# Products of a tile of ones in two idle stretches of a transformer block's prologue

## The edit

GpSimd makes the tile of ones `ones_r` as its first instruction (it was VectorE's sixth memset). TensorE multiplies this tile by itself 56 times before its first product, and 64 times between the qkv products of the first sequence and the gate products. The results go to columns 384 to 511 of PSUM bank 7, which nothing reads at that time. The wait for `s_xv[0]` now also stands ahead of the second stretch.

```diff
         @block.gpsimd
         def _(pool):
+            nc.gpsimd.memset(ones_r[:, :].bitcast(F32), 1.0).then_inc(s_ones, 1)
             nc.gpsimd.memset(ident[:, :], 0.0).then_inc(s_ident0, 1)
...
         @block.tensor
         def _(pe):
 
+            def keep_clock(bank, count):
+
+                for _ in range(count):
+                    nc.tensor.matmul(psum[:, bank, 3 * P:4 * P], ones_r[:, :], ones_r[:, :], start=True, stop=True)
+
+            pe.wait_ge(s_ones, 1)
+            keep_clock(7, 56)
             pe.wait_ge(s_silu, 1)
             pe.wait_ge(s_modraw, 32)
...
             qkv(0, 0)
             pe.wait_ge(s_mod, 2)
             qkv(0, 1)
+            pe.wait_ge(s_xv[0], 3)
+            keep_clock(7, 64)
             for i, kind in enumerate((2, 5)):
                 last = mod_product(psum[0:SEQS, 6 + i, 0:H], lambda k, rows: silu[0:rows, k, :],
                                    lambda k, rows: raw_mod[0:rows, k, kind * H:(kind + 1) * H])
...
             nc.vector.memset(b2_rows[:, :].bitcast(F32), 0.0)
-            nc.vector.memset(ones_r[:, :].bitcast(F32), 1.0)
             nc.vector.memset(table_in[:, :], 0.0)
```

More of the change, by code:

```diff
@@ L176, in ln_bank @@
             return (4, 5, 3) if which else (6, 7, 4) if isinstance(n, int) and n == 0 else (6, 7, 6)
-        s_const = sem("constants_made")
+        s_const, s_ones = sem("constants_made"), sem("ones_ready")
         s_ident0, s_ident = sem("identity_zeroed"), sem("identity_ready")
```

## What the kernel has to compute

```python
mod = jax.nn.swish(c) @ w_mod + b_mod
sh_msa, sc_msa, g_msa, sh_mlp, sc_mlp, g_mlp = jnp.split(mod, 6, axis=1)
xn = _ln(x) * (1 + sc_msa[:, None, :]) + sh_msa[:, None, :]
qkv = xn @ w_qkv + b_qkv
...
q = _ln(q, g_q)
k = _ln(k, g_k)
attn = jax.nn.softmax(jnp.einsum('bhqd,bhkd->bhqk', q, k) * HD ** (-0.5), axis=-1)
o = jnp.einsum('bhqk,bhkd->bhqd', attn, v)
o = o.transpose(0, 2, 1, 3).reshape(B, N, H) @ w_proj + b_proj
x = x + g_msa[:, None, :] * o
xn2 = _ln(x) * (1 + sc_mlp[:, None, :]) + sh_mlp[:, None, :]
h = jax.nn.gelu(xn2 @ w1 + b1, approximate=True)
x = x + g_mlp[:, None, :] * (h @ w2 + b2)
```

## Baseline

| | us |
|---|---|
| median of 3 runs | 366.87 (363.86 to 368.96) |
| span of the profiled execution | 362.6 |
| TensorE busy | 319.7 (88%) |
| VectorE busy | 275.5 (76%) |
| ScalarE busy | 201.0 (55%) |
| first product of TensorE starts | 8.93 |
| first stack transpose starts | 45.13 |

### Profiler output for the unedited kernel

How to read it: one execution, slowest core, us unless ns; L and a number is a source line. 1 busy time by engine, 2 the same in 40 slices (tenths; PEclk the granted TensorE clock), 3 DMA queues, 4 the chain that set the end, 5 groups by cost and what they waited for, 6 DMA issues and landing times.

```text
span 362.6 us, 8201 instructions
## 1 busy us (share of the span) xinstructions
PE 319.7 (88%) x2796; PEld 281.6 (78%) x2796; DVE 275.5 (76%) x776; ACT 201.0 (55%) x326; POOL 71.3 (20%) x156
## 2 busy tenths in 40 slices
PE   0879169937999999999999999999999999879895
PEld 0878056826699969995999599959995999469895
DVE  7696985777789788879887988798879876535522
ACT  1056238335666865686567656774777477733331
POOL 1026010061017001700071007100710071000000
PEclk9999758976999999999999999999999999987999
DMA  6990002001200220012001200120101010100010
GB/s 164 259 343 32 1 3 83 2 0 36 65 3 1 61 74 3 0 59 73 0 0 47 83 0 0 32 98 0 49 0 52 2 49 3 52 2 0 0 51 33
DMA packets 12510, 16.43 MB, mean 45 GB/s; under 512 B 1490, under 2 KB 11190, under 8 KB 12483
## 3 DMA queue, kind: packets, MB, share of 16 engines
q1 hardware_dynamic: 12482, 16.08, 15.2%
HBM read 13.69 MB, written 2.38 MB: 44 GB/s over the span
## 4 chain that ended last, share of the span: by engine, by line
PE 69%; DVE 3%; issue 2%; ACT 1%; DVEq 0%; ACTq 0%
PE psum L249 30%; PE psum L532 16%; PE psum L489 7%; PE psum L476 5%; PE psum L457 4%; PE psum L433 2%; PE psum L647 2%; PE psum L502 2%; DVE arena L1049 1%; PE psum L528 1%; ACT arena L722 0%; DVE xs_lo_mlp L914 0%; ACT arena L763 0%; PE psum L503 0%; DVE arena L1011 0%
## 5 line engine op out<-in xcount | busy, mean ns | idle before, releaser
L763 ACT ACTIVATE arena<-psum 128x1024 f32<-128x1024 f32 x64 | 61.7, 1024 | 9.0 <-PE psum L476 8.2
L778 ACT ACTIVATE arena<-psum 128x512 f32<-128x512 f32 (+1 forms) x40 | 22.1, 553 | 50.3 <-PE psum L249 50.2
L370 POOL TENSOR_TENSOR arena<-arena,gain 128x288 f32<-128x288 f32 x16 | 12.2, 761 | 192.0 <-DVE arena L967 192.0
L1041 DVE TENSOR_TENSOR hid_lo<-arena,hid_hi 128x512 fp32r<-128x512 f32 (+1 forms) x40 | 25.7, 643 | 30.0 <-ACT hid_hi L778 30.0
L457 PE MATMUL psum<-ident_r,qk_stack 128*128 128x128 f32 x256 | 29.8, 264 | 17.9 <-DVE qk_stack L978 12.0
L532 PE MATMUL psum<-w_hi,hid_hi 128*128 128x288 f32 x144 | 44.9, 312 | 0.0
L532 PE MATMUL psum<-w_lo,hid_hi 128*128 128x288 f32 x144 | 42.8, 297 | 0.0
L457 PEld LDWEIGHTS psum<-ident_r,qk_stack 128*128 128x128 f32 x256 | 27.1, 150 | 20.2 <-ACT gate_rows L801 8.4
L532 PE MATMUL psum<-w_hi,hid_lo 128*128 128x288 f32 x144 | 42.7, 297 | 0.0
L489 PE MATMUL psum<-arena,v_ext 128*32 128x256 f32 x512 | 34.5, 387 | 0.3 <-ACT arena L763 0.3
L476 PE MATMUL psum<-qT,kT 55*128 55x256 f32 x256 | 29.4, 330 | 2.7 <-DVE arena L1049 1.4
(11 more groups left out here) (142 smaller groups left out, 793.2 us busy)
## 6 DMA issues: line engine op xcount, KB each, us to landing
x_ln<-in_x SPq DMA_DIRECT2D x8, 288.0 KB, 2.9
arena<-in_x SPq DMA_DIRECT2D x8, 288.0 KB, 3.0
out<-arena SPq DMA_DIRECT2D x8, 288.0 KB, 2.2
arena<-in_w_mod SPq DMA_DIRECT2D x1, 1296.0 KB, 12.5
arena<-in_w SPq DMA_DIRECT2D x1, 1296.0 KB
arena<-in_w SPq DMA_DIRECT2D x1, 1152.0 KB
arena<-gate_scratch SPq DMA_DIRECT2D x8, 144.0 KB, 3.5
gate<-gate_scratch SPq DMA_DIRECT2D x8, 144.0 KB, 3.0
```

The costliest lines, as they stand in the source:

```text
L370: nc.gpsimd.tensor_tensor(q_gained[:, t, :].rearrange("p (h d) -> p h d", d=HD), qk_norm[:, t, 0:H].rearrange("p (h d) -> p h d", d=HD), g ...
L763: nc.scalar.activation(prob[:, u % 4, :].rearrange("p (c n) -> p c n", c=2), psum[:, score_bank(u):score_bank(u) + 2, :], ACT.Exp).then_in ...
L778: last = nc.scalar.activation(dst[:, i % 2, 0:n], psum[:, hidden_bank[i % 2], 0:n], ACT.Gelu_apprx_tanh)
L1041: nc.vector.tensor_tensor(hid_lo[:, i % 2, 0:n], hidden[:, i % 2, 0:n], hid_hi[:, i % 2, 0:n], ALU.subtract).then_inc(s_hs, 1)
```

## Timing with the edit

New time over old: 1.0056, so slower.

| | before | after |
|---|---|---|
| median of 20 runs, us | 366.59 (363.79 to 369.07) | 367.86 (364.96 to 370.11) |
| ratio to before | 1 | 1.0056, 95% interval 1.0030 to 1.0083 |
| span of the profiled execution, us | 362.6 | 365.9 |
| ScalarE starts to round w1, us | 25.61 | 26.64 |
| VectorE's split of w2, us | 31.77 to 37.91 | 32.43 to 38.93 |

What follows compares the result with a forecast made beforehand. The prediction took VectorE, not TensorE, to set the pace where the first stretch acts. Nothing for the first fill and 0.45 x 1.2, some 0.5 us, gained by the second gave 366.2 us, between 363.6 and 368.6 us.

Steps and rivals of the forecast that it cites:

- The first fill costs nothing, 8.6 us at most: Prologue start: 56 products at up to 0.15 us take 8.6 us at most, while TensorE waits for the load until 8.93 us.
- Warm products before 34 us buy nothing: First stretch: VectorE's split of w2, 31.77 to 37.91 us, keeps everything behind it waiting, whenever the qkv products end.
- 64 products take 4 to 7 us, the gate products end by 44.3 us: Second stretch: fill, then 3.08 us of gate products, ending between 41.5 and 44.3 us, leaving 1 to 3.5 us idle.
- VectorE sets the pace, so late work of TensorE is covered: Prologue: VectorE sets the pace where the first stretch acts, and covers most transpose groups behind the second.
- The rival that the prediction priced at 368.4 us: Fill runs long or gate products miss ScalarE's copy at 43.86 us; everything behind moves about 1.5 us; no chance given.
- 45 in 100 that the clock holds through the transposes, worth 1.2 us: Behind the second fill: full clock on the last two transpose groups and first scores saves about 1.2 us, weighted some 0.5 us.

## Looking back

### Why the prediction was wrong

It forecast 366.2 us, slightly faster than before, as a sum of nothing for the first fill and 0.5 us of gain for the second. The kernel went the other way, to 367.86 us in the median of 20 runs, ratio 1.0056 (1.0030 to 1.0083).

**The main cause.** The first fill's unrolled instructions make the load of w1, the first MLP weight, land about 1 us late. With the change ScalarE starts to round w1 at 26.64 in place of 25.61 us. GpSimd's split of w1 is then 1.02 us late, VectorE's split of w2 (the second) ends 2.72 us after it as before, and the first scores come 1.06 us late. In the profiled run the other 2.2 us of the 3.3 us at the end come in the first two passes, where TensorE's full clock returns later (near 60.8 in place of 57.5 us, and near 95 in place of 88 us). That it is the instructions and not the products is shown by changing only how the fill is issued: with both fills and 28 products in the first, unrolled, the kernel was at 1.0039 of before (1.0005 to 1.0073) and w1 late; with the same 28 from a hardware loop it was at 0.9951 (0.9918 to 0.9984) and w1 in time.

What carries the delay is argued. One packet of 0.02 MB on an instruction queue went from the stretch 23 to 24 us to 20 to 21 us, and in eight traces w1 was late exactly where this packet lay ahead of 21 us. That it is TensorE's fetch follows from its moving with TensorE's instructions alone; that it delays w1 by taking a turn on one DMA engine is argued from its size and time. The traces don't tell the engine, and with the loop the packet also lay in the load of w1, at 22 to 23 us, without delaying it. The Trainium skill, "Runtime: NRT & Kernel Launch", "Instruction fetch mechanics", says that an engine's instruction store is refilled in blocks of 16 KiB through a DMA queue of its sequencer's own, and that crossing a block boundary is mostly hidden. The traces agree with the block (0.02 MB in one packet); if this fetch is what delayed w1, it was not hidden here.

**"The first fill costs nothing, 8.6 us at most."** This step failed, twice. It took the duration of a transpose (1.23 us for 8) for that of a product of ones; the product took 0.218 us, so 56 took 12.21 us and the modulation columns began at 12.99 in place of 8.93 us. The mis-sized duration was not what cost: with the fill halved, over at 7.22 us, and VectorE no longer waiting for the modulation, the kernel was still slower (367.86 us beside 366.34 us). What the step put at nothing without a reason were the instructions, and they brought the 1 us.

**"Warm products before 34 us buy nothing."** Not tested, for there were none: the first fill's products took 0.218 us each to the end, and the qkv products from 27.92 us ran at the slow pace of 0.24 us each until 33.5 us, where before the change they were at 0.13 us from 30.2 us on. With their later start this put the second fill at 36.09 us, 1.9 us behind where the gate products had begun.

**"64 products take 4 to 7 us, the gate products end by 44.3 us."** Mis-sized. The transposes' own durations would make 64 products 6.8 us at full clock (8 x 0.85) and 9.8 us at half (8 x 1.23). Measured were 7.26 us from 36.09 us, so the gate products ended at 46.36 us, behind the 45.13 us at which the transposes had started.

**"VectorE sets the pace, so late work of TensorE is covered."** It held for the modulation columns and for the gate products: ScalarE waited 1.42 us for the gates and the first transposes began 1.96 us late, but the scores only 1.06 us, about as late as the end of VectorE's split of w2 (1.02 us). The rival that the prediction priced at 368.4 us, late gate products, came near the measured time by luck: with the second fill alone the gates were late too (ScalarE waited 1.16 us) and the kernel was at 0.9985 of before (0.9954 to 1.0016).

**"45 in 100 that the clock holds through the transposes, worth 1.2 us."** It didn't hold through them. It held for the first sixteen (0.88 and 0.89 us for eight) and fell near 50.6 us, and in the other traces with a second fill it fell between 47.3 and 50.3 us. The last two groups and the first scores, the only ones that the prediction had on the path, ran as before: 1.28 us for eight transposes (before 1.29), 1.23 us for eight scores (before 1.22). So the 0.5 us never came. The step also left out when full clock returns. In the profiled run it came back near 60.8 in place of 57.5 us and near 95 in place of 88 us; ScalarE's fifth exponential waited 1.08 us for scores in place of 0.17 us. This makes 1.06 us of delay into 3.3 us at the end of that trace. It does not come from the second fill as such: with 28 thin products alone full clock came back as late (60.7 and 94.9 us), and with the looped first fill and the second it came back as before (57.6 and 88.3 us).

**What stays open.** Why full clock returns late in some runs. The times come in groups by the mean granted clock. Of the changed kernel, four of 20 runs at 0.961 took 365.0 to 365.4 us, and nine at 0.947 took 368.3 to 370.1 us; of before only 2 of 20 took over 368.5 us. In the kernels with a second fill, 17 of 24 runs with w1 in time had a mean clock of 0.96 or more (363.5 to 365.4 us), but only 8 of 44 with w1 late (365.0 to 366.4 us). So w1 seems to cost about 1 us directly and the rest through the clock, but what ties the two is not shown. Without the second fill there is no such loss: with 56 products the kernel was at 1.0003 (0.9971 to 1.0036), with 28 thin ones at 1.0009 (0.9980 to 1.0039), though the first transposes came 0.9 us late; both intervals still hold a loss of 0.9 us. Where the looped version's gain lies was not settled either, since its one trace has a span of 362.5 us beside 362.6 us of before.

### What to carry to other kernels

Instructions are a load, too: before adding an unrolled stretch to a prologue that is full of weight loads, look in the DMA queue table, in narrow windows, for the instruction packets, and see where added instructions move them; here a hardware loop of four times 7 products did the work of 28 unrolled ones and left w1 in time. Price a filler by rows of the same operation with its own weight load, not by a transpose that looks alike. Keeping a clock up through an idle stretch is worth something only if it holds up to the work on the path, so read the granted clock to where full clock returns in the next busy stretch before counting a gain.

### What the runs showed of the hardware that was not expected

The 56 products of the first fill ran for 12.2 us without a gap and never got faster; the 64 of the second ran at 0.113 us each from the start, behind the qkv products that had brought the clock up. The streamed columns did not matter at the pace of 0.218 us. The thin fill, 8 columns in place of 128, in the timeline:

```profile
0.99 6.13 PE L416 MATMUL psum<-ones_r 128*128 128x8 f32 x28 [0.99 <-POOL ones_r L325]
```

It took 0.219 us a product, the same as with 128 columns, so each seems to be paced by its own weight load; no run varied that load. The Trainium skill, "TensorE: Matmul & The Clock Gate", "Back-to-back issue gap", gives 128 columns divided by 1.2 GHz as the gap of an isolated product at the low clock, which is an estimate of 0.107 us; measured here, with a weight load for every product, it was 0.218 us, and that figure decides. The granted clock can't be read at the start of a trace: PEclk showed 1.00 in all the windows up to 40 us of the kernel before, while its first qkv products from 26.97 us ran at 0.24 us each and those from 30.2 us at 0.13 us. Durations of like products show the clock there.

VectorE's split of w2 seems to have made hardly any headway while GpSimd's split of w1 ran beside it. In the three traces with w1 in time it took 6.14 to 6.20 us, 3.42 to 3.49 us of it beside GpSimd's; in the five with w1 late 6.47 to 6.50 us, with 3.75 to 3.79 us. What is left is 2.7 us in all eight. For comparison, VectorE's split of the 1728 columns of w_qkv, with GpSimd idle, took 1.96 us, which makes an estimate of 2.9 us for these 2592. The profile's spans of GpSimd are rough. Why the two splits don't run side by side was not tested.
